# Constant-tile products in eight pauses of TensorE, and two value copies moved on ScalarE

**Profiler page.** The page is one execution under the profiler, slowest core; times in us unless marked ns, Lnnn a source line. Parts: engine busy times, 40 slices in busy tenths (PEclk is TensorE's granted clock), DMA queues, the critical chain, the costliest instruction groups (busy, mean ns, idle before and its releaser), DMA issues.

```text
span 342.5 us, 5897 instructions; the slowest of 8 cores (336.0 to 342.5 us)
## 1 busy us (share of the span) xinstructions
PE 317.1 (93%) x2401; PEld 247.5 (72%) x2401; DVE 181.5 (53%) x316; ACT 183.1 (53%) x286; POOL 91.5 (27%) x111
## 2 busy tenths in 40 slices
PE   8689999998999999999999999986877999998996
PEld 3357788877999999999989858765745677764453
DVE  1839978885756545455441245788744232304251
ACT  1346798993433433442344268676846498870131
POOL 3037998899900000000000100117260030002000
PEclk9989999999999999999999999899887699999999
DMA  6997610003300000000005100215999599995000
GB/s 155 187 274 265 201 48 2 0 0 63 114 2 1 2 0 2 5 26 2 1 2 164 38 0 2 91 63 124 230 267 226 136 307 327 206 215 124 0 2 6
DMA packets 19477, 33.21 MB, mean 97 GB/s; under 512 B 2997, under 2 KB 14586, under 8 KB 18554
## 3 DMA queue, kind: packets, MB, share of 16 engines
q1 hardware_dynamic: 19450, 32.83, 37.0%
HBM read 26.50 MB, written 0.03 MB: 77 GB/s over the span
## 4 chain that ended last, share of the span: by engine, by line
PE 78%; DVE 7%; ACT 6%; DMA 4%; issue 2%; POOL 1%; SPq 1%; POOLq 0%; DVEq 0%; ACTq 0%
PE ps L1580 16%; PE ps L1853 6%; PE ps L1869 6%; DMA wq<-in_L_xattn_Wq 4%; PE ps L1534 4%; PE ps L1535 4%; PE ps L1536 4%; PE ps L1563 4%; PE ps L1561 4%; PE ps L1562 4%; PE ps L1474 2%; PE ps L1616 2%; PE ps L2015 1%; PE ps L1611 1%; PE ps L1721 1%
## 5 line engine op out<-in xcount | busy, mean ns | idle before, releaser
L780 ACT ACTIVATE p_sb<-s_sb,shift 128x1024 f32<-128x1024 f32 x32 | 36.8, 1152 | 64.3 <-DVE s_sb L1176 64.3
L1580 PEld LDWEIGHTS ps<-ctx_nat,p_sb 128*128 128x128 f32 x512 | 61.8, 191 | 5.4 <-ACT p_sb L780 2.9
L1580 PE MATMUL ps<-ctx_nat,p_sb 128*128 128x129 f32 x512 | 62.5, 275 | 2.1 <-ACT p_sb L780 2.1
L1176 DVE TENSOR_TENSOR s_sb<-ps,k_stats 128x1024 f32<-128x1024 f32 x32 | 39.1, 1223 | 44.2 <-PE ps L1563 40.8
L633 POOL TENSOR_TENSOR k_stats<-k_stats,neg_half 128x16 f32<-128x16 f32 x16 | 46.4, 2901 | 1.3
L1061 DVE TENSOR_REDUCE k_stats<-sq 128x4 f32<-128x512 f32 x64 | 42.1, 683 | 6.6 <-ACT sq L768 5.5
L768 ACT ACTIVATE sq<-ps 128x512 f32<-128x512 f32 x64 | 37.4, 602 | 9.4 <-PE ps L1536 4.2
L935 ACT ACTIVATE xb_p<-ps,xb_shift 128x1024 f32<-128x1024 f32 x32 | 35.5, 1114 | 10.9 <-PE ps L1853 8.9
L1534 PE MATMUL ps<-wk_hi,ctxT_hi 128*128 128x512 f32 x64 | 28.8, 450 | 1.3 <-DVE wk_lo L1051 0.9
L1853 PE MATMUL ps<-xb_qT,xb_kT 96*128 96x256 f32 x128 | 27.0, 331 | 1.3 <-ACT xb_p L935 0.7
L1561 PE MATMUL ps<-q_hi,ctxT_hi 128*128 128x512 f32 x64 | 27.8, 435 | 0.0
(11 more groups left out here) (386 smaller groups left out, 527.5 us busy)
## 6 DMA issues: line engine op xcount, KB each, us to landing
xb_kT<-xb_khi SPq DMA_DIRECT2D x16, 256.0 KB, 5.1
mo_gate<-in_L_ffn_gate_proj SPq DMA_DIRECT2D x4, 896.0 KB, 14.2
mo_up<-in_L_ffn_up_proj SPq DMA_DIRECT2D x4, 896.0 KB, 16.1
mo_down<-in_L_ffn_down_proj SPq DMA_DIRECT2D x4, 896.0 KB, 20.0
wq<-in_L_xattn_Wq SPq DMA_DIRECT2D x2, 1024.0 KB, 17.7
wo<-in_L_xattn_Wo SPq DMA_DIRECT2D x1, 2048.0 KB, 16.5
w<-in_L_ffn_w SPq DMA_DIRECT2D x2, 1024.0 KB, 6.8
xb_kT<-xb_klo SPq DMA_DIRECT2D x8, 256.0 KB, 7.0
```

Of the source, the lines that this page charges most:

```text
L1176: dve.tensor_tensor(s_sb[:, i % 2, :, :].rearrange("p c (h s) -> p c h s", h=G), ps[:, 2 * (i % 2):2 * (i % 2) + 2, :].rearrange("p c (h s ...
L1580: last = pe.matmul(at, p_sb[:, i % 2, t, h * S:(h + 1) * S], ctx_nat[:, c, 0:C + 1], start=first and h % 2 == 0, stop=(c2 == NC // 2 - 1 a ...
```

**Old kernel.**

| What | Value |
| --- | --- |
| time, median of 2 runs | 343.2 us (341.81 to 344.59) |
| the profiled execution's own time | 344.21 us |
| its span (slowest core, 7) | 342.5 us; the other cores 336.0 to 340.9 |
| busy, share of span | TensorE 93%, VectorE 53%, ScalarE 53%, GpSimd 27% |
| TensorE's mean granted clock, 8 cores | 0.958 to 0.973 of full |
| chain that ended last, by engine | TensorE 78%, VectorE 7%, ScalarE 6%, DMA 4% |
| scores of the second cross attention (L1853) | 128 matmuls, mean 331 ns, 6% of the chain |
| its sums (L1869) | 512 matmuls, mean 296 ns, 6% of the chain |

**Reference program.**

```python
x = x + L0_xattn(ln(x), ctx)   # 16 heads of 128, RMS-normed q and k, softmax over 2048 keys, @ Wo
x = x + L0_attn(ln(x))         # causal self attention, 16 heads of 16: qkv = x @ w_in + b_in, @ w_out + b_out
x = x + L0_ffn(ln(x))          # bitlinear(w1) -> silu -> gelu -> layernorm -> bitlinear(w2); rows to 8 bits, weights ternary
x = x + L1_xattn(ln(x), ctx)   # 16 heads of 16; q and k layernormed per head; softmax over 2032 keys
                               # plus a second softmax over the last 16 keys with weights of their own; @ Wo + bo
x = x + L1_attn(ln(x))         # one causal head of 256
x = x + L1_ffn(ln(x))          # router over 16 experts, the best 4, silu(x @ gate) * (x @ up) @ down
```

**Patch.**

`warm_up` gets a bank as a second argument, and eight calls of it with 3 to 9 products (38 in all) are put on TensorE between the self attention's start and the first scores of the second cross attention. Each stands between work that TensorE has finished and a wait that follows; where the bank needs it, waits are moved ahead of it or added. On ScalarE the copies `values(4)` and `values(5)` and the weight copies 6 and 7 are now made before the squares of the feed-forward block instead of after them. Nothing else is changed.

```diff
--- before.py
+++ after.py
@@ -887,13 +887,12 @@
             values(2)
             values(3)
             k_high(3)
-            weight_copies(4, 6)
+            values(4)
+            values(5)
+            weight_copies(4, 8)
             for b in range(B):
                 act.wait_ge(M["ff_normed"], b + 1)
                 act.activation(ff_sq[:, b, :], ff_h2[:, b, :], ACT.Square, accum_out=ff_ss[:, 1, b:b + 1]).then_inc(M["ff_ss_done"], 1)
-            weight_copies(6, 8)
-            values(4)
-            values(5)
             k_high(4)
             single_head_copy(0)
             values(6)
@@ -1509,10 +1508,10 @@
                     pe.matmul(ps[:, 5, 0:1], ones[0:1, :], gain_max[:, :], start=True, stop=True).then_inc(M["small_psum"], 1)
 
 
-            def warm_up(n):
+            def warm_up(n, bank=7):
 
                 for _ in range(n):
-                    pe.matmul(ps[:, 7, :], warm[:, :], warm[:, :].unsqueeze(1).to_broadcast([P, 4, P]), start=True, stop=True)
+                    pe.matmul(ps[:, bank, :], warm[:, :], warm[:, :].unsqueeze(1).to_broadcast([P, 4, P]), start=True, stop=True)
 
             pe.wait_ge(M["dve_chain"], 1)
             warm_up(22)
@@ -1696,6 +1695,7 @@
             for b in range(TBLOCKS):
                 k_block(b)
             xn_transposes(1)
+            warm_up(3)
             pe.wait_ge(M["xnT_ready"], 2)
             pe.wait_ge(M["sa_w_loaded"], 128)
             for t, bank in ((1, 7), (0, 1)):
@@ -1766,6 +1767,8 @@
             k_spread(3)
             for u in range(4):
                 v_block(u)
+            pe.wait_ge(M["xb_k_norm"], 3)
+            warm_up(5, RK_BANKS[TBLOCKS])
             for b in range(TBLOCKS, KBLOCKS):
                 k_spread(b)
             v_block(4)
@@ -1798,8 +1801,9 @@
             v_block(6)
             v_block(7)
             single_head_transpose(1)
+            pe.wait_ge(M["wqT_done"], 8)
+            warm_up(6, 4)
             pe.wait_ge(M["ff_q_done"], 2)
-            pe.wait_ge(M["wqT_done"], 8)
             for g in range(2):
                 for t in range(4):
                     last = pe.transpose(ps[:, 4 + g, t * P:(t + 1) * P], ff_h[:, 0, (4 * g + t) * P:(4 * g + t + 1) * P], ident[:, :])
@@ -1818,16 +1822,20 @@
             pe.wait_ge(M["xb_q_ready"], 3)
             pe.wait_ge(M["xb_v_done"], VBLOCKS)
             pe.matmul(ps[:, 1, 0:D], ones[0:1, :], xb_bq[0:1, :], start=True, stop=False)
+            warm_up(6, 0)
             xn_transposes(3)
+            pe.wait_ge(M["sb_w_done"], 3)
+            warm_up(3, SB_BANKS[4])
             pe.wait_ge(M["xnT_ready"], 3)
             for kc in range(KC):
                 last = pe.matmul(ps[:, 1, 0:D], xnT[:, kc, :], xb_wq[:, kc, :], start=False, stop=(kc == KC - 1))
             last.then_inc(M["xb_q_psum"], 1)
             single_head_product(1)
+            pe.wait_ge(M["x_updated"], 3)
+            pe.wait_ge(M["xb_k_norm"], KBLOCKS)
+            warm_up(9, QT_BANKS[0][0])
             pe.wait_ge(M["xb_qk_high2"], 1)
             pe.wait_ge(M["xb_qk_low"], 1)
-            pe.wait_ge(M["x_updated"], 3)
-            pe.wait_ge(M["xb_k_norm"], KBLOCKS)
             for bank, first, last in QT_BANKS:
                 for j in range(first, last):
                     done = pe.transpose(ps[0:PW, bank, (j - first) * S:(j - first + 1) * S], xb_qn[:, j, :, :].bitcast(F32).rearrange("p b i -> p (b i)"), ident[:, :])
@@ -1839,6 +1847,7 @@
                 if m == 0:
                     pe.wait_ge(M["xb_kT0_loaded"], 12 * 16)
                     pe.wait_ge(M["sb_w_done"], 4)
+                    warm_up(3, 4)
                 if m == UNITS // 2:
                     pe.wait_ge(M["xb_kT1_loaded"], 12 * 16)
                 if m == 0 or m == 2:
```

**Effect.** Run time went down by 0.89%.

The changed kernel takes 341.38 us (median of 43 runs) against 343.5 us of the kernel before (median of 42). The ratio is 0.9911, 95% interval 0.9889 to 0.9934, which is 3.1 us of 343.5 (the two medians, over all executions, differ by 2.1 us). The profiled execution took 342.61 us, its slowest core, 7, 340.9 us. The ratio is taken over the executions that no lower clock of a whole die disturbed; the profiled one lies a little above the fastest, but the medians of its two dies, 335.6 and 335.4 us, lie together, so it is read here core by core.

A forecast was written before the change was run, and what follows sets the result against it. The prediction held TensorE short of clock, not work, with part of the chain at half speed. Its terms, 3.5 + 1.0 + 0.4 - 0.4 = 4.5 us off 343.2 us, gave 338.7 us, range 335.8 to 342.8 us.

The forecast's parts named there:

- First term: Slow stretch of the second cross attention, 262.3 to 272.1 us: with the clock kept up, 3.5 us come off.
- Second term: Query product at 251.91, 2.09 us at half clock: gives back 1.0 us if the clock stays up.
- Third term: Moved value copies: values' products start about 3 us earlier, but transposes wait for VectorE's rounding; only about 0.4 us shows.
- Fourth term: Added products outlast pauses of only 0.5 us, by about 0.1 us each in four places: 0.4 us lost.

**Why the prediction was right, and where its sizes were off.**

The prediction was 4.5 us off 343.2 us, with the cause that the products keep the clock up at the entry of the second cross attention. Measured were 3.1 us (ratio 0.9911, 0.9889 to 0.9934). The direction and the main cause were right; of the other terms one was too large, one had the wrong sign, one was too small, and one event was not foreseen. The interval leaves out the 4.5 us: the size was too large by 1.4 us.

**The main cause is the granted clock at the entry of the second cross attention.** In the kernel before it was at 0.50 for 6.8 to 13.7 us there, on seven of eight cores, and twelve constant products, nine ahead of the transposes of the queries and three ahead of the first scores, keep it at 1.00 from the first scores on (but behind two stalls, see below). With only these twelve added to the kernel before, the stretch from the first scores to the last sums took 43.4 to 44.1 us on all eight cores instead of 47 to 49 us on seven of eight, and the kernel took 342.57 us against 346.77 (ratio 0.9849, 0.9782 to 0.9917). With these twelve taken out of the changed kernel the stretch was back at 47.9 us and the time at 346.19 against 345.77 us. The Trainium skill says in TensorE: Matmul & The Clock Gate, Part 1, that the array's clock has a throttled and a full state, 1.2 and 2.4 GHz, and that activity releases the throttle. In the stretch that the change touches the traces agree: the windows within one state stand at 0.50 or 1.00. Elsewhere they show a third level, 0.81, near the end of the span on two cores before and four after.

**First term, 3.5 us from that stretch: the mechanism was right, and the size agrees partly by luck.** The median core gave 3.75 us (47.75 to 44.00), but that holds the stalls described below. The four cores without one took 43.2 or 43.3 us, a gain of 4.5. The sum had been taken from the ratio of the same four scores and sixteen sums at either clock, 2.16 us to 1.24 us, which gives 4.1 us, less 0.6 for ScalarE's exponentials. That deduction was not needed, and the stalls, which were not in the sum, took about as much.

**Second term, 1.0 us from the query product at full clock: the product was read correctly, its stage gave 0.5 us.** The product itself went from 2.09 to 0.97 us in core 7. But the median of its stage (from the second feed-forward product to the first scores) fell only from 13.1 to 12.6 us. Six products ahead of the feed-forward transposes were not enough to hold the clock in five of eight cores: there it fell between 240 and 242 us, and the stage took 12.6 or 12.9 us; where it stayed full, 12.2 or 12.3. With twelve in that pause (and the six of the self attention gone) it stayed full in all cores, and the stage took 12.2 us, which is 0.9 us off.

**Third term, 0.4 us from the moved value copies: wrong.** Alone they gave a ratio of 1.0034 (0.9977 to 1.0091), and the feed-forward stage did not shorten (22.0 us against 21.55; 21.85 in the changed kernel). The step that failed was to count as gained a wait that only moved: 3.05 us ahead of the values' products became 3.34 us ahead of the feed-forward transposes (one core of each kernel). The values' products started 3 us earlier, but VectorE's rounding still ended last behind them, and a slow stretch still came, in core 4 from 243.1 us, with the transposes that follow the rounding.

**Fourth term, 0.4 us lost to overruns of 0.1 us in four places: mis-sized.** The self attention alone (from the bias product of the keys to the first feed-forward product) lost 0.8 us, 31.65 to 32.45, and got 0.65 of it back when its two calls, three products each, were taken out (31.8). The forecast priced the three products ahead of the output product at full clock and held that ScalarE sets the pace there. With these calls the stage takes 32.45 or 32.5 us, in five kernels without them 31.5 to 31.8. In seven of eight cores the clock falls about there, in most of them just ahead of the three, after 32 narrow products of 17 columns, and then the three take 1.39 us on the chain. Products that come after the fall cost double, and no profile shows that they shorten the slow stretch.

**Not foreseen: a stall of 1.1 to 1.6 us on four of eight cores, amid sixteen sums, and a fallen clock behind it on two.** These two took 48.2 and 49.7 us for the cross attention where their neighbours took 43.2, and the metric is the slowest core. This is a large part of why the time fell by less than the 4.5 us that a core without it gains in this stage (47.75 to 43.2); how large, one profiled execution cannot say. TensorE waits there for its next block of instructions. The stall sits at a fixed count of instructions: within the work it moved by exactly twelve instructions when twelve were removed ahead of it, and two of them in one core lie 256 instructions apart (128 matmuls with their weight loads). All 27 such stalls of this stage, in seven kernels, end 1.31 to 1.74 us after a 16 KB packet of a DMA queue of kind "instruction". In the changed kernel that packet ended 1.3 to 1.6 us before the 1601st matmul on the four cores that stood, and 2.8 to 5.2 us before it on the four that did not. In the kernel before it ended 2.3 to 8.7 us ahead of the 1601st, and no core stood there; its three stalls, of 0.4 to 0.6 us, came at the 2110th. Both things that the change does bring the place nearer to the packet: the added products put it earlier in the work, and at full clock TensorE gets there sooner (the 1601st starts at 264.6 to 269.3 us instead of 270.0 to 275.5). The Trainium skill, Advanced Engine Details and Errata, section ISA Cache, gives 256 instructions as one cache line, and Runtime: NRT & Kernel Launch, section Instruction fetch mechanics, calls the cost of crossing such a block "mostly hidden". The spacing agrees with the traces. The cost, where it shows, is 0.26 to 2.26 us, so in this kernel it is not always hidden. Why the packet starts late on some cores stays open.

**What to carry to other kernels.**

Where a stage runs at half clock, take the gain from rows of the same work at either clock, and put the filling products in the last pauses ahead of the stage, since here the last two of eight calls brought the whole gain of the stage. Look at the clock of every core at the place of each call: products put behind a fall are paid at half speed, on the chain, and give nothing. Where an engine stands amid uniform work and waits for nothing that the profile shows, look for the last packet of its instruction queue. When the metric is the slowest of many cores, read the stage times of all of them, for an event that strikes one core in four sets the time.

**What the runs showed of the hardware that was not expected.**

- In the second cross attention TensorE stands for 0.26 to 2.26 us at four fixed counts of its program, the first and the last 1024 instructions apart, and only where the 16 KB packet of the instruction queue ended less than 1.8 us before (seven kernels, eight cores each). Constant products added ahead move the place within the work.
- A stall of 1.64 us early in the cross attention was followed by a clock of 0.50, for 6.8 to 13.7 us, in three of the four cores that had one: two of the changed kernel (49.7 and 48.2 us for the cross attention) and one of the kernel whose six products were moved out of the self attention (51.1 us). The fourth kept its clock through this stall and one of 2.26 us, and took 47.8 us. Stalls of 1.09 us in two cores of the changed kernel were followed by no fall (44.7 and 44.8 us against 43.2).
- The granted clock stood at 0.81 for the last 10 to 14 us on some cores, two of the kernel before and four of the changed one, and this stretch then took 1.3 us longer.
- One execution ran with all eight cores at a granted clock near 0.65 and took 446.64 us; nothing in the kernel explains it, since three others of the same kernel took 341.01 to 344.85 us.
